# Four PSUM banks per row tile in two sets, scores by row groups, values in column strips, and the second LayerNorm folded into the products after it

**Profile.** The page is one execution under the profiler, slowest core; times in us unless marked ns, Lnnn a source line. Parts: engine busy times, 40 slices in busy tenths (PEclk is TensorE's granted clock), DMA queues, the critical chain, the costliest instruction groups (busy, mean ns, idle before and its releaser), DMA issues.

```text
span 132.6 us, 2159 instructions; the slowest of 8 cores (129.2 to 132.6 us)
## 1 busy us (share of the span) xinstructions
PE 114.5 (86%) x799; PEld 106.9 (81%) x799; DVE 67.8 (51%) x204; ACT 53.2 (40%) x96; POOL 36.4 (27%) x55
## 2 busy tenths in 40 slices
PE   5679879993489979990998999999999799999991
PEld 4368569991369969990897999799999699999991
DVE  2339886339526433699425219774703825714411
ACT  7663634790421785213409422537520263013300
POOL 7506870641997040282400000510000240000000
PEclk9999999999755799998569999999999999999999
DMA  3999996024302200243001003421010000020011
GB/s 91 231 244 334 255 337 144 8 62 99 79 10 50 55 9 0 62 101 79 0 0 45 0 0 82 99 64 40 2 40 5 15 25 0 0 80 4 0 40 40
DMA packets 8027, 9.38 MB, mean 71 GB/s; under 512 B 1454, under 2 KB 6574, under 8 KB 7888
## 3 DMA queue, kind: packets, MB, share of 16 engines
q1 hardware_dynamic: 7872, 8.19, 23.4%
q10 hardware_dynamic: 144, 1.05, 2.3%
HBM read 5.04 MB, written 1.05 MB: 46 GB/s over the span
## 4 chain that ended last, share of the span: by engine, by line
PE 65%; DVE 17%; DMA 6%; ACT 5%; issue 2%; SPq 2%; POOL 1%; DVEq 0%; POOLq 0%; ACTq 0%
PE sc L683 8%; PE fb L731 6%; DMA bt<-maskT 6%; PE fb L758 6%; PE fb L732 5%; PE fb L733 5%; PE fb L760 5%; PE fb L759 5%; DVE x L983 3%; PE fb L740 3%; DVE on L979 3%; PE my L561 2%; DVE st L986 2%; PE my L704 2%; ACT x1n L431 2%
## 5 line engine op out<-in xcount | busy, mean ns | idle before, releaser
L731 PE MATMUL fb<-x1h,wi 128*128 128x256 f32 x64 | 19.9, 311 | 1.0 <-DVE x L1035 1.0
L758 PE MATMUL fb<-wo,hh 128*128 128x256 f32 x64 | 19.5, 305 | 0.0
L480 ACT ACTIVATE hh<-fb 128x512 fp32r<-128x512 f32 x16 | 9.6, 599 | 24.3 <-PE fb L740 24.3
L732 PE MATMUL fb<-x1l,wi 128*128 128x256 f32 x64 | 19.1, 298 | 0.0
L733 PE MATMUL fb<-x1h,wi 128*128 128x256 f32 x64 | 19.0, 296 | 0.0
L759 PE MATMUL fb<-wo,hh 128*128 128x256 f32 x64 | 18.4, 288 | 0.0
L760 PE MATMUL fb<-wo,hl 128*128 128x256 f32 x64 | 18.4, 287 | 0.0
L1029 DVE SCALAR_TENSOR_TENSOR hl<-fb,hh 128x512 fp32r<-128x512 f32 x16 | 11.0, 690 | 14.4 <-ACT hh L480 14.4
L683 PEld LDWEIGHTS sc<-vv,pT 128*128 128x128 f32 x128 | 15.2, 192 | 0.2
L683 PE MATMUL sc<-vv,pT 128*128 128x34 f32 x128 | 15.0, 271 | 0.0
L731 PEld LDWEIGHTS fb<-x1h,wi 128*128 128x128 f32 x64 | 13.2, 207 | 1.8 <-DVE x L1035 1.7
(11 more groups left out here) (134 smaller groups left out, 255.6 us busy)
## 6 DMA issues: line engine op xcount, KB each, us to landing
qs<-qh SPq DMA_DIRECT2D x24, 64.0 KB, 2.0
xt<-x SPq DMA_DIRECT2D x4, 256.0 KB, 9.4
wi_raw<-wiT SPq DMA_DIRECT2D x2, 512.0 KB, 8.8
wo_raw<-woT ACTq DMA_DIRECT2D x1, 1024.0 KB, 10.7
y<-x SPq DMA_DIRECT2D x8, 128.0 KB, 1.7
qs<-ql SPq DMA_DIRECT2D x12, 64.0 KB, 2.0
kbd<-km SPq DMA_DIRECT2D x16, 32.0 KB, 3.8
lb_raw<-lowT SPq DMA_DIRECT2D x1, 392.0 KB
```

Source lines behind the costliest of these rows:

```text
L480: act.activation(hh[:, 2 * i:2 * i + 2, :], pairs_of(fb[i]), ACT.Relu).then_inc(hh_done.sem, 1)
L731: pe.matmul(out, wi[:, 0, k, c], x1h[:, f % 2, k, :], start=k == 0, stop=False)
L732: pe.matmul(out, wi[:, 0, k, c], x1l[:, f % 2, k, :], start=False, stop=False)
L758: pe.matmul(o, hh[:, i, c], wo[:, i, 0, :], start=i == 0, stop=False)
```

**Old kernel.**

| What | Value |
|---|---|
| time, median of 3 runs | 133.74 us (133.43 to 135.0) |
| the profiled execution: span of its slowest core | 132.6 us (cores 129.2 to 132.6) |
| mean granted TensorE clock of the slowest core | 0.936 |
| PE busy | 114.5 us, 86% of the span |
| VectorE (DVE) / ScalarE (ACT) / GpSimd (POOL) busy | 67.8 / 53.2 / 36.4 us |
| share of the chain that ended last | PE 65%, DVE 17%, DMA 6%, ACT 5% |

**Task.**

```python
# cross attention, 16 heads of 16, no projection of the output
xn = layernorm(x); q = (xn @ Wq.T + bq) / sqrt(16); k = ctx @ Wk.T + bk; v = ctx @ Wv.T + bv
probs = softmax(q @ k.T + (1 - mask) * -10000)
x = x + tanh(g_xattn) * (probs @ v)
# feed-forward of width 1024, the low-rank term of the one expert of 8 that the gate picks, rank 4
xn = layernorm(x); e = argmax(xn @ gate_W.T + gate_b)
h = relu(xn @ wi_W.T + wi_b + (xn @ lora_A[e].T) @ lora_B[e].T)
x = x + tanh(g_ffn) * (h @ wo_W.T + wo_b)
```

**Patch.** The banks become two sets of four, and tile `u` uses set `u % 2` for everything, from the turned `x` to the output. The stacked operands and their DMA copies go: the second scores of every tile are 24 products that contract over 32 partitions each, four row groups into four banks (`scores`), and 8 more subtract the maxima (`less_maxima`). These last need the maxima at four groups of partitions, so `turn_max` becomes eight float32 products. The values are computed turned: each product fills 32 output partitions for all 256 rows (`values`), the sums of the probabilities come from products of their own (`denominators`), and ScalarE and VectorE copy both out for PE to turn back (`turn_context`, `turn_sums`). The second LayerNorm is no longer applied. PE turns `x1` itself, the gate weights are centred once, the biases are scaled by the row's standard deviation, the row mean enters the hidden layer as rows of the low-rank product times the column sums of `wi` (`weight_sums`), and the output is scaled by the reciprocal deviation. VectorE subtracts and adds for whole tiles at once after the values. The orders of all engines are new.

```diff
--- before.py
+++ after.py
-        fb = [bank("fb%d" % i) for i in range(FB)]
-        sc = [bank("sc0"), bank("sc1")]
-        mx, my = bank("mx"), bank("my")
-        v_ps = my[:, 0:D]
-        gate_ps = my[:, 0:NT * 2 * GW].rearrange("p (t a g) -> p t a g", t=NT, a=2)
-        ucT_ps = my[:, T:2 * T]
-        nmT_ps = [my[0:H, 0:T]] + [mx[0:H, 0:T]] * (U - 1)
...
+        banks = [[bank("ps%d%d" % (s, i)) for i in range(4)] for s in range(2)]
...
+        def turned_ps(u):
+            return banks[u % 2][0]
+
+        def q_ps(u):
+            return banks[u % 2][3]
...
-            def normalize_x1(a):
-                shift2.wait(act, a)
-                x1T_full.wait(act, a - 1)
-                for t in range(NT):
-                    act.activation(x1n[:, t, :], x1[:, a, t, :], ACT.Identity, bias=sh2[:, a, t:t + 1], scale=ri2[:, a, t:t + 1]
-                                   ).then_inc(x1n_done.sem, 1)
-
...
+            def context_out(a):
+                pv_full.wait(act, a)
+                act.activation(cT[:, :, :], pairs_of(ctxT_ps(a)), ACT.Copy).then_inc(cT_done.sem, 1)
 
...
+                ms_done.wait(dve, a)
+                for t in range(NT):
+                    dve.scalar_tensor_tensor(lg[:, t, :], gb_b[:, :], ms[:, a, t, 1:2], gate_ps(a)[:, t, 0, :], ALU.mult, ALU.add).then_inc(gate_hi.sem, 1)
...
+            def weight_sums(c):
+                pe.wait_ge(clear_done, 4)
+                if c == 0:
+                    pe.wait_ge(kl_done, KT)
+                for k in range(KT):
+                    pe.wait_ge(wi_in[k], DMA)
+                    last = pe.matmul(w_ps[c][3 * PR:P, :], ones32[:, :], wi_raw[:, k, c * 512:(c + 1) * 512], start=k == 0, stop=k == KT - 1)
+                last.then_inc(w_full, 1)
...
+                    pe.wait_ge(clear_done, 1)
+                for t in range(NT):
+                    smax_done.wait(pe, a, KT * t + 1)
+                    for i in range(PT):
+                        last = pe.matmul(nmT_ps(a)[i * PR:(i + 1) * PR, t * P:(t + 1) * P], nm[:, a, t, :], ident[:, :], start=True, stop=True)
+                last.then_inc(mT_full.sem, 1)
+
...
+            def scores(a, g):
+                if g == 0:
+                    ql_done.wait(pe, a)
+                    if a % PARTS == 0:
+                        pe.wait_ge(kml_done, by_batch(a) + 1)
+                for k, q in ((km, qh), (km, ql), (kml, qh)):
+                    for i in range(PT):
+                        r = slice(i * PR, (i + 1) * PR)
+                        pe.matmul(score_ps(a, i)[:, g * T:(g + 1) * T], k[r, by_batch(a), g, 2 * i:2 * i + 2, :].rearrange("p h k -> p (h k)"),
+                                  q[r, a % 2, g, :], start=False, stop=False)
+
+            def less_maxima(a):
+                if a == 0:
+                    pe.wait_ge(hot_done, 1)
+                mT_done.wait(pe, a)
+                for g in range(KT):
+                    for i in range(PT):
+                        r = slice(i * PR, (i + 1) * PR)
+                        last = pe.matmul(score_ps(a, i)[:, g * T:(g + 1) * T], hot[r, g, :, :].rearrange("p h k -> p (h k)"),
+                                         mr[r, a % 2, :], start=False, stop=g == KT - 1)
+                        if g == KT - 1:
+                            last.then_inc(sT_full.sem, 1)
+
...
-            def values(a, i):
-                if i == 0:
-                    if a == 0:
-                        pe.wait_ge(vone_done, 2)
-                        smax_done.wait(pe, 0)
-                    else:
-                        pT_done.wait(pe, a)
-                pT_done.wait(pe, a, i)
-                for t in range(NT):
-                    for j in (2 * i, 2 * i + 1):
-                        v = vv[:, by_batch(a), j, :, :].rearrange("p h v -> p (h v)")
-                        last = pe.matmul(sc[t][:, j * 2 * VW:(j + 1) * 2 * VW], pT[:, j, t * P:(t + 1) * P], v, start=True, stop=True)
-                    if i == NQ - 1:
-                        last.then_inc(pv_full.sem, 1)
...
+            def values(a):
+                if a == 0:
                     pe.wait_ge(v_done, 2 * NB)
+                for g in range(KT):
+                    for i in range(PT):
+                        if g == 0:
+                            pT_done.wait(pe, a, i)
+                        last = pe.matmul(ctxT_ps(a)[i * PR:(i + 1) * PR, g * T:(g + 1) * T],
+                                         vv[:, by_batch(a), g * PT + i, :, :].rearrange("p h v -> p (h v)"), pT[:, a % 2, i, g, :], start=True, stop=True)
+                last.then_inc(pv_full.sem, 1)
+
+            def denominators(a):
+                if a == 0:
+                    pe.wait_ge(sums_done, 1 + 2 * KT)
+                for g in range(KT):
+                    for i in range(PT):
+                        if g == 0:
+                            pT_done.wait(pe, a, max(i, 1))
+                        last = pe.matmul(sums_ps(a)[i * PR:(i + 1) * PR, :], sums_of[:, g, :], pT[:, a % 2, i, g, :],
+                                         start=g == 0, stop=g == KT - 1)
+                last.then_inc(den_full.sem, 1)
+
+            def turn_context(a):
+                cT_done.wait(pe, a)
+                for t in range(NT):
+                    for g in range(KT):
+                        last = pe.transpose(ctx_ps(a)[:, t * D + g * P:t * D + (g + 1) * P], cT[:, g, t * P:(t + 1) * P], ident[:, :])
+                last.then_inc(c_full.sem, 1)
+
...
-            scores_for_max(0, 0, 1)
-            first_scores(0)
-            scores_for_max(0, 2)
+            queries(0)
...
+            scores(0, 0)
+            scores(0, 1)
+            less_maxima(0)
+            scores_for_max(1, 0, 1, 2, 3)
+            denominators(0)
+            values(0)
+            turn_max(1)
+            turn_sums(0)
+            turn_context(0)
+            score_bias(1, 2, 0, 3, 1)
+            scores(1, 0)
+            scores(1, 1)
             turn_x1(0)
-            smax_done.wait(pe, 1, 0)
-            keep_warm(fb[0], 2)
-            gate(0, 0)
+            less_maxima(1)
             hidden_base(0, 0)
-            gate(0, 1)
-            hidden_base(0, 2)
-            turn_max(1)
-            hidden_base(0, 4)
...
```

More of the change, by code:

```diff
@@ L269, in _ @@
             sp.dma_start(lb_raw[0:LK, :], lowT).then_inc(lb_in, DMA)
+            load_x(2)
             sp.dma_start(wob_b[:, :], wo_b.partition_broadcast(P)).then_inc(wob_in, DMA)
-            load_x(2)
             load_x(3)
[L273 to L280, removed]
+            for f in range(U):
                 for t in range(NT):
@@ L365, in _ @@
-            lowrank_low()
             keys_high(1)
+            scale_x1(0)
+            rstd_x(3)
+            wo_low(0)
+            output_scale(0)
+            wo_low(2)
             keys_low(1)
-            wo_low(0, 2)
+            wo_low(4, 6)
             output_bias(0)
-            rstd_x(3)
-            wo_low(4, 6)
-            for a in range(1, U):
-                rstd_x1(a)
-                output_bias(a)
+            output_bias(1)
+            scale_x1(1)
+            scale_x1(2)
@@ L376, in _ @@
+            output_scale(1)
+            output_scale(2)
+            output_bias(2)
+            scale_x1(3)
+            output_scale(3)
+            output_bias(3)
         @block.scalar
@@ L438, in split_queries @@
             def split_queries(n):
[L439 removed]
                 if n == 0:
                     act.wait_ge(bq_done, 1)
[L442 to L446 removed]
+                q_full.wait(act, n)
+                for g in range(KT):
+                    act.activation(qh[:, n % 2, g, :], q_ps(n)[:, g * T:(g + 1) * T], ACT.Identity, bias=bq_c[:, g:g + 1]
@@ L462, in probabilities @@
-            def probabilities(a, *banks):
-                for i in banks:
+                act.activation(mr[:, a % 2, :], nmT_ps(a)[:, 0:T], ACT.Copy).then_inc(mT_done.sem, 1)
+            def probabilities(a, *rows):
+                for i in rows:
                     sT_full.wait(act, a, i)
-                    if i == 0 and a > 0:
-                        pv_full.wait(act, a - 1)
-                    act.activation(pT[:, 2 * i:2 * i + 2, :], pairs_of(fb[i] if a == 0 else sc[i % 2]), ACT.Exp).then_inc(pT_done.sem, 1)
+                    act.activation(pT[:, a % 2, i, :, :], pairs_of(score_ps(a, i)), ACT.Exp).then_inc(pT_done.sem, 1)
@@ L557, in batch_values, with gate_means, weight_sums @@
                 last.then_inc(v_full, 1)
+            def gate_means():
+                pe.wait_ge(pack_in, DMA)
+                pe.wait_ge(clear_done, 2)
+                for k in range(KT):
+                    last = pe.matmul(g_ps, mean_of[:, :], g_raw[:, k, :], start=k == 0, stop=k == KT - 1)
+                last.then_inc(g_full, 1)
+            def weight_sums(c):
+                pe.wait_ge(clear_done, 4)
+                if c == 0:
+                    pe.wait_ge(kl_done, KT)
+                for k in range(KT):
```

(245 more changed lines are left out.)

687 lines of the change are left out of this document (278 added, 409 removed).

**Predicted.** PE was taken to bound the kernel in most stretches, but not around 37 and 67 us. The sum was 133.7 - 11 - 1.5 - 2.5 + 3.8 = 122.5 us, with a range of 115 to 131.

**Outcome.** New time over old: 0.949, so faster.

| What | Before | After |
|---|---|---|
| time, median of the runs made together (4 each) | 134.34 us (133.43 to 135.0) | 127.41 us (127.32 to 127.5) |
| ratio of the two | | 0.949, 95% interval 0.943 to 0.955 |
| the profiled execution: span of its slowest core | 132.6 us | 125.6 us |
| mean granted TensorE clock of that core | 0.936 | 0.959 |
| PE busy | 114.5 us | 109.8 us |

The change makes the kernel faster by 6.9 us. Some runs of every kernel are slower because the cores of one die get a lower clock; the times here are medians of all runs, but the ratios leave those runs out, so a ratio can differ from the quotient of two medians.

What follows compares the result with a forecast made beforehand.

Steps and rivals of the forecast that it cites:

- The second hole, near 67 us: One of two stretches where PE is not the bound: 68 matmul records at clock 0.77, 8.1 us of work in 15 us.
- some 11 us back from the two stretches: Around 37 and 67 us, where about 16 us are lost: shorter waits for the second LayerNorm give some 11 us back.
- the other three terms: PE's work per tile 1.5 us less in all, first tile's scores 2.5 us less, column sums of `wi` 3.8 us more.
- The strongest way to a slower kernel: Strips run one after another: some 25 us more, outweighing the 11, ending near 148 us; slower by over 2%: 0.12.
- the saving of 0.4 us a tile: PE's values, sums, context turn, scores and maxima, with strips side by side: some 0.4 us saved a tile, 1.5 in all.
- Shorter scores of the first tile: PE's scores for the first tile, 32 products at 0.12 us, shrink by 2.5 us.
- the column sums of `wi` to cost 3.8: Added PE products: eight records over 512 columns at 0.48 us, one after another in a shared strip, add 3.8 us.

**Why the prediction was right in its direction and range, and too hopeful by 5 us.**

The forecast was 122.5 us, with a range of 115 to 131. Measured were 127.41 us against 134.34 for the kernel before, a ratio of 0.949 (0.943 to 0.955).

**The main cause of the gain is that PE stands and crawls less while attention hands over to the feed-forward part.** The kernel before lost 16.3 us there: 8.5 us of waits, 7.3 of them for the second LayerNorm's result (about 1.4 of these because the second tile's residual, ahead of it, met a GpSimd split of the output weights and took 2.18 us in place of 0.75), and half of 15.7 us at half clock. The kernel after loses 10.5 us: waits of 5.5 and 1.0 us and half of 8.0 us at half clock. Over the whole span PE's idle time falls by 2.3 us and the loss at half clock by 3.85, 6.2 of the 7.0 us between the profiled spans. The second hole, near 67 us, is gone: its stretch holds 148 matmul records in 15 us at full clock, where it held 68 at 0.77.

**The fold is needed for it, and not enough.** With the normalization put back into the changed kernel it took 140.13 us, 1.053 of the kernel before, and PE waited 9.4 us for normalized tiles on the slowest core. With the normalization left out of the old kernel it took 131.7 us, 0.976 of it. The fold alone, in the old orders, gives 2.4%, the banks, products and orders alone lose 5.3%, and together they gain 5.1%. The order that brings the next tile's work forward also leaves nothing behind which two GpSimd steps and two ScalarE passes could hide. How much of the rest belongs to the banks, the products or the order was not taken apart. Nor was the kernel before run with its split of the output weights moved away from the second tile's residual, so the 1.4 us of that meeting are read from the trace and not shown by a run.

**The step that failed: some 11 us back from the two stretches.** That term measured 5.8 us, 16.3 lost before and 10.5 after. The waits were to be mostly too short for the clock to fall; one of 5.5 us (4.7 or 4.8 on the other seven cores) came instead, with 8.0 us at half clock behind it. The prediction foresaw that the first tile's routing would leave a gap, but not its size. The fourteen VectorE operations from gate to rows, 2.5 us of work, took 8.8 us, because GpSimd ran its splits of the output weights, its key products and its bias additions over them back to back. A small VectorE operation of the routing that took 0.25 us in later tiles took 1.94 us here, and it and two after it ended within 0.05 us of the end of a GpSimd operation (41.92 and 41.88, 44.37 and 44.32, 45.70 and 45.68 us, each a start and a duration added up). With nothing changed but a wait that holds GpSimd's large operations until the first routing is over, the kernel took 121.6 us (121.16 to 122.49), 0.909 of the kernel before. This one collision cost the change about 4% of the time, 5 to 6 us. Without it the time is within 1 us of the forecast of 122.5 us, but partly by luck: the other three terms, 1.5 and 2.5 us less and 3.8 more, add up to almost nothing, and each was off, as told below. The Trainium skill says of this, in "SBUF — State Buffer" under "Who interferes with whom", that a VectorE instruction with two SBUF inputs contends with a GpSimd instruction that reads SBUF, that copies and casts can contend too, that a reduction does not, and that the loser blocks until the other ends. The trace agrees on each: 1.94 us for the first kind, 1.28 us for a cast of 128x8, 0.17 us for the reduction between them.

**PE's own work: side by side, as forecast.** The sums of the probabilities and the values were put at 1.0 us each for a tile, if four strips work at once. In the first tile both together run from 27.83 to 29.78 us. The rows are these, from the chain that ended last (sums, values, turn of the second tile's maxima, turn of the sums, turn of the context, the second tile's biases and its scores):

```profile
27.83 1.15 PE ps L683 x16
28.98 0.81 PE ps L672 x16
29.78 0.49 PE ps L630 x15
30.28 0.55 PE ps L699 x4
30.83 0.48 PE ps L691 x4
31.31 0.92 PE ps L639 x4
32.23 0.91 PE ps L650 x23
```

The strongest way to a slower kernel, strips one after another with 7.7 us a tile for values and sums, did not happen. The 24 score products over 32 rows (23 of them recorded) take 0.91 us, where one after another at 0.12 us they would take 2.9, an estimate. "TensorE: Matmul & The Clock Gate" of the Trainium skill, "Part 3: Packing small matmuls — row/col tiling", gives a measured 3.07 times for four row tiles of 512 columns; here, with 256 columns, 2.9 over 0.91 is 3.2. But the saving of 0.4 us a tile was too high. The rows above are one tile's set of steps, taken from two tiles; they sum to 5.3 us, and 0.25 us for subtracting the maxima make 5.6. Before, the values took 3.4 us, the turn of the maxima 0.24 and four groups of bias and stacked scores 0.47 each, 5.5 in all. What the values save, the turns of maxima, sums and context take back.

**Two terms that hardly counted.** Shorter scores of the first tile were to save 2.5 us and the column sums of `wi` to cost 3.8. (The 2.5 is not worked out: 32 products at 0.12 us are 3.8 us, and four at a time they would be 1.0. The sums measured 3.4 us on the chain.) The first tile's values end at 29.8 us in both kernels, so the saved products did not bring them forward. Without the column sums the kernel took 129.33 us, no less than with them, and the median core took about 124.4 us in both. On a core at full clock the sums put off the second tile's scores by 1.4 us, but the first hidden product by only 0.2, because PE waits there for VectorE's maxima. Up to 17 us the chain that ended last goes through the mask: its transfer until 10.8 us, two GpSimd passes over it until 14.8 us, then GpSimd's and ScalarE's part of the next tile's normalization.

So the sum came out, by the profiled spans, as 7.0 us less: 6.2 from PE's idle time and clock, and 0.8 from all the rest together.

**What to carry to other kernels.**

Taking a step out of a chain pays where the order around it has work for the freed engine, and a new order pays where the chain is short enough; try the two together and each alone before one is called useless. When a chain of small VectorE operations gates PE, look at what GpSimd does at that time before counting the operations: here one wait on GpSimd was worth 4%, almost as much as the whole rewrite. Do not charge or credit PE's products at their full length in a stretch where PE waits for other engines; find first which engine sets its end. Here 3.4 us of products were worth 0.2 us at the next such end.

**What the runs showed of the hardware that was not expected.**

A VectorE operation on 128x8 elements takes 0.17 us alone and 1.28 us beside GpSimd's work on 128x512. A chain of fourteen small operations met one GpSimd instruction after another and took 8.8 us against 2.5, so its length followed GpSimd's single instructions and not the data that VectorE moves.

In the run without the column sums the slowest core's PE was busy for 0.59 of the 2 us around a wait of 1.4 us, and the granted clock fell from 1.0 (14 to 18 us) to 0.54 (20 to 23 us). Core 1 fell too, to 0.51. Core 2 had the same wait of 1.4 us, with PE busy for the same 0.59 of the 2 us, and stayed at 1.0. So a wait of this length can be followed by half clock on some cores of a run and not on others, and the slowest core decides the time.
